# A vision tower's expert tiles: late tiles in pairs, weights copied four tiles ahead, two dump blocks

## What was changed

Tiles 12 to 43 are taken in twos. For a pair TensorE turns the rows of both tiles, the second into bank 6 (`turn_rows` with `b=6`), and runs the 64-row matmuls of both tiles in one block (`low_pair`); the 128-row matmuls of each tile (`up_top`) follow, with the `down` of the pair before between them. In every tile the 64-row matmuls now come ahead of the 128-row ones. There are four `w1f` buffers, and VectorE copies a tile's weights four tiles ahead. `rows_in` also copies a row's gate weight and id out of `xq` into `gid`, so that `xq` can be loaded again as soon as its rows are turned and copied, where it had to wait for the scaling. Tiles without rows use two dump blocks in turn, and the scatter of such a tile doesn't wait for that of the empty tile before it.

```diff
         XP = 4 * NPAD
+        W1N = F + F // 2 + KH
+        with nc.sbuf_tensor("w1f2", [P, W1N], fp32) as w1f2, nc.sbuf_tensor("w1f3", [P, W1N], fp32) as w1f3:
+            pass
         xpar = sb("xpar", [P, XP])
         resid = sb("resid", [P, NT * D])
         XHI, XLO, XHL, XH1 = range(4)
...
             pass
-        W1N = F + F // 2 + KH
         w1x = sb("w1x", [P, E, W1N])
-        w1f = [sb(f"w1f{v}", [P, W1N]) for v in range(2)]
-        sb("w1_rest", [P, WB - (E + 2) * W1N - 48])
+        w1f = [sb(f"w1f{v}", [P, W1N]) for v in range(2)] + [w1f2, w1f3]
+        sb("w1_rest", [P, WB - (E + 2) * W1N - 288])
         NX, KH0 = 4, 2
         XE = KF * W2T
         xin = [wb[:, n * XE:(n + 1) * XE].rearrange("p (k t) -> p k t", k=KF) for n in range(NX)]
...
                 def load_rows(t, u):
                     row = sp.value_load(rowtab[0:1, t:t + 1] if isinstance(t, int) else rowtab[0:1, bass.ds(t, 1)],
-                                        min_val=0, max_val=E * REGION)
+                                        min_val=0, max_val=E * REGION + P)
                     sp.dma_start(xq[u][:, :], queue[bass.ds(row, P), :]).then_inc(xq_in[u], 16)
                 def next_rows(t):
-                    sp.wait_ge(y_scaled, t - U + 3)
+                    sp.wait_ge(xt_ready, t - U + 2)
                     load_rows(t, t % U)
                 def pad_rows(e0, e1):
                     for e in range(e0, e1):
                         row = sp.value_load(padtab[0:1, e:e + 1], min_val=e * REGION, max_val=e * REGION + NTOK)
-                        sp.dma_start(queue[bass.ds(row, P), :], padrow[:, :]).then_inc(pad_w, 16)
+                        sp.dma_start(queue[bass.ds(row, P), :], padrow[0][:, :]).then_inc(pad_w, 16)
                 sp.wait_ge(tables, 1)
                 for p in range(2):
...
                 for t in range(9, NEARLY):
                     next_rows(t)
-                sp.wait_ge(pad_w, 16 * (E + 1))
+                sp.wait_ge(pad_w, 16 * (E + 2))
                 sp.wait_ge(tables, 3)
                 for p in range(2):
                     sp.wait_ge(scat[p], 64 * ((NIT + 1 - p) // 2))
                 with sp.Fori(NEARLY // U, NLOOP) as i:
                     for u in range(U):
-                        sp.wait_ge(y_scaled, i * U + (u + 3 - U))
+                        sp.wait_ge(xt_ready, i * U + (u + 2 - U))
                         load_rows(i * U + u, u)
-                sp.wait_ge(w_acc0, 16)
+                sp.wait_ge(w_acc0, 32)
                 for j in range(2):
                     sp.wait_ge(acc_w[j], 16 * NIT)
                 sp.wait_ge(added, NTILE + U)
...
                         act.wait_ge(y_full, t - 1)
                     for c in range(KH):
                         last = nc.scalar.activation(hidt[v][:, c, :], bank[1 + 2 * v + c % 2][:, c // 2 * P:(c // 2 + 1) * P], ACT.Gelu,
-                                                    bias=w1f[v][:, F + F // 2 + c:F + F // 2 + c + 1])
+                                                    bias=w1f[u % 4][:, F + F // 2 + c:F + F // 2 + c + 1])
                     last.then_inc(gelu_done, 1)
                 def scale(t, u):
                     act.wait_ge(y_added, t + 2)
                     act.wait_ge(added, t + 1)
                     nc.scalar.activation(yout[u][:, :], ysum[u % 2][:, :], ACT.Copy,
-                                         scale=xq[u][:, D:D + 1]).then_inc(y_scaled, 1)
+                                         scale=gid[u][:, 0:1]).then_inc(y_scaled, 1)
                 act.dma_start(wtok[:, 0:KH0, :], tok_wt[:, 0:KH0, :]).then_inc(head_w, 16)
...
                 for t in range(3, NEARLY):
                     gelu(t + 1, t + 1)
                     scale(t, t % U)
+                gelu(NEARLY + 1, NEARLY + 1)
                 def body(i, more=True):
                     for u in range(U):
-                        if u < U - 1 or more:
-                            gelu(i * U + (u + 1), u + 1)
                         scale(i * U + u, u)
+                        if u < U - 2 or more:
+                            gelu(i * U + (u + 2), u + 2)
                 with act.Fori(NEARLY // U, NLOOP - 1) as i:
                     body(i)
...
                     link(nc.vector.scalar_tensor_tensor(rowf[:, n], tif[:, n], done[:, 0:1], before[:, n], ALU.add, ALU.subtract))
                     link(nc.vector.tensor_tensor(rowf[:, n], rowf[:, n], used[:, n], ALU.mult))
                     link(nc.vector.scalar_tensor_tensor(rowf[:, n], et[:, n], float(REGION), rowf[:, n], ALU.mult, ALU.add))
+                    link(nc.vector.tensor_scalar(held, tii[:, n], 1, None, ALU.bitwise_and))
+                    nc.vector.tensor_scalar(used[:, n], used[:, n], -1.0, float(P), ALU.mult, ALU.add)
+                    link(nc.vector.tensor_copy(heldf, held))
+                    link(nc.vector.tensor_tensor(heldf, heldf, used[:, n], ALU.mult))
+                    link(nc.vector.tensor_tensor(rowf[:, n], rowf[:, n], heldf, ALU.add))
                     nc.vector.tensor_copy(rowtab[:, late], rowf[:, n])
                     nc.vector.memset(same[:, 0:1], 0.0)
                     nc.vector.tensor_scalar(held, tii[:, NEARLY - 1:NTILE - 1], 2, None, ALU.arith_shift_right)
                     link(nc.vector.tensor_tensor(same[:, 1:NLATE], et[:, 1:NLATE], et[:, 0:NLATE - 1], ALU.is_equal))
-                    link(nc.vector.tensor_tensor(same, same, used[:, n], ALU.mult))
-                    nc.vector.tensor_scalar(same, same, 16.0 / P, -16.0, ALU.mult, ALU.add)
+                    nc.vector.tensor_scalar(same, same, 16.0, -16.0, ALU.mult, ALU.add)
                     link(nc.vector.tensor_scalar(heldf, held, 16.0, None, ALU.mult))
                     link(nc.vector.tensor_tensor(held, heldf, same, ALU.subtract))
                     link(nc.vector.tensor_scalar(before[:, n], et[:, n], float(E - 1), None, ALU.min))
...
                 def w1_in(t, u):
                     e = dve.value_load(exptab[0:1, t:t + 1] if isinstance(t, int) else exptab[0:1, bass.ds(t, 1)],
                                        min_val=0, max_val=E - 1)
-                    if not isinstance(t, int) or t >= 2:
-                        dve.wait_ge(gelu_done, t)
-                    nc.vector.tensor_copy(w1f[u % 2][:, :], w1x[:, :, :].rearrange("p e n -> p (e n)")[:, bass.ds(e * W1N, W1N)]).then_inc(w1_ready, 1)
-                def rows_in(t, u):
+                    if not isinstance(t, int) or t >= 4:
+                        dve.wait_ge(gelu_done, t - 2)
+                    nc.vector.tensor_copy(w1f[u % 4][:, :], w1x[:, :, :].rearrange("p e n -> p (e n)")[:, bass.ds(e * W1N, W1N)]).then_inc(w1_ready, 1)
+                def rows_in(t, i, u, b=0):
                     v = u % 2
                     dve.wait_ge(xt_full, t + 1)
-                    nc.vector.tensor_copy(x0[v][:, :], bank[0][:, 0:P])
-                    nc.vector.tensor_copy(x1[v][0:D1, :], bank[0][0:D1, P:2 * P])
-                    nc.vector.tensor_copy(x1[v][D1:P, :], bank[0][0:D1, P:2 * P]).then_inc(xt_ready, 1)
-                    if not isinstance(t, int) or t >= 2:
-                        w1_in(t, u)
+                    dve.wait_ge(xq_in[u], i * 16 + 16)
+                    if not isinstance(t, int) or t >= 4:
+                        dve.wait_ge(y_scaled, t - 1)
+                    nc.vector.tensor_copy(gid[u][:, :], xq[u][:, D:D + 2])
+                    nc.vector.tensor_copy(x0[v][:, :], bank[b][:, 0:P])
+                    nc.vector.tensor_copy(x1[v][0:D1, :], bank[b][0:D1, P:2 * P])
+                    nc.vector.tensor_copy(x1[v][D1:P, :], bank[b][0:D1, P:2 * P]).then_inc(xt_ready, 1)
                 def add_bias(t, i, u):
                     e = dve.value_load(exptab[0:1, t:t + 1] if isinstance(t, int) else exptab[0:1, bass.ds(t, 1)],
                                        min_val=0, max_val=E - 1)
-                    dve.wait_ge(xq_in[u], i * 16 + 16)
                     dve.wait_ge(added, t + 1)
-                    nc.vector.tensor_copy(idx[u][:, :], xq[u][:, D + 1:D + 2])
+                    nc.vector.tensor_copy(idx[u][:, :], gid[u][:, 1:2])
                     dve.wait_ge(y_full, t + 1)
                     dve.wait_ge(y_scaled, t + 1)
                     nc.vector.tensor_tensor(ysum[u % 2][:, :], bank[y_bank(t)][:, 0:D],
...
                     if t == 6:
                         late_tables()
                     add_bias(t, t // U, t % U)
+                w1_in(NEARLY + 2, NEARLY + 2)
+                w1_in(NEARLY + 3, NEARLY + 3)
                 def body(i, more=True):
-                    for u in range(U):
-                        if u < U - 2 or more:
-                            rows_in(i * U + (u + 2), u)
-                        add_bias(i * U + u, i, u)
+                    for u in range(0, U, 2):
+                        if u == 0:
+                            rows_in(i * U + 2, i, 2)
```

(124 more changed lines are left out.)

## The program it belongs to

```python
def _L0_ffn_ref(x, gate_w, gate_b, w1, b1, w2, b2):
    ...
    gate_probs = jax.nn.softmax(x_flat @ gate_w + gate_b, axis=-1)
    topk_probs, topk_idx = jax.lax.top_k(gate_probs, TOP_K)
    topk_probs = topk_probs / jnp.sum(topk_probs, axis=-1, keepdims=True)
    h = jax.nn.gelu(jnp.einsum('nc,ech->neh', x_flat, w1) + b1[None], approximate=False)
    expert_out = jnp.einsum('neh,ehc->nec', h, w2) + b2[None]
    sel = jnp.take_along_axis(expert_out, topk_idx[:, :, None], axis=1)
    combined = jnp.sum(topk_probs[:, :, None] * sel, axis=1)
h = _L0_tok_ref(x, L0_tok_W, L0_tok_b)
h = concatenate(class token, h)
h = h + _L0_attn_ref(_layernorm(h, axis=-1), ...)
h = h + _L0_ffn_ref(_layernorm(h, axis=-1), ...)
```

## Baseline

| | |
|---|---|
| time, median of 3 runs | 551.54 us (549.98 to 552.58) |
| the profiled execution's own time | 551.03 us |
| its span | 549.3 us |
| PE busy | 529.1 us (96%) |
| PEld busy | 499.2 us (91%) |
| DVE busy | 342.2 us (62%) |
| ACT busy | 257.0 us (47%) |
| POOL busy | 184.4 us (34%) |
| granted TensorE clock, mean | 0.993 |

### Profiler output for the unedited kernel

One profiled execution on the slowest core, in us unless ns is written; L12 is line 12 of the kernel. 1 busy time (PEld: TensorE's weight loads), 2 busy tenths in 40 slices (PEclk: granted clock), 3 DMA queues, 4 the chain that ended last, 5 costly groups with the idle time before them and its releaser, 6 DMA issues.

```text
span 549.3 us, 13734 instructions
## 1 busy us (share of the span) xinstructions
PE 529.1 (96%) x4707; PEld 499.2 (91%) x4708; DVE 342.2 (62%) x1007; ACT 257.0 (47%) x671; POOL 184.4 (34%) x211
## 2 busy tenths in 40 slices
PE   8999999999999999999999999899999999999991
PEld 7989989999999999999999988889999999999981
DVE  3896778686776867697876785564444444444430
ACT  1453355555555445555455454344444444444440
POOL 6332100142414142241414145753333333333332
PEclk9999999999999999999999999999999999999997
DMA  8872191010101010110104531343232223232221
GB/s 325 203 280 85 30 298 30 7 27 19 30 12 33 7 34 16 24 29 20 34 7 108 216 130 32 73 89 45 45 53 43 43 41 46 42 45 42 45 30 14
DMA packets 31307, 37.51 MB, mean 68 GB/s; under 512 B 8442, under 2 KB 27160, under 8 KB 30744
## 3 DMA queue, kind: packets, MB, share of 16 engines
q1 hardware_dynamic: 18714, 23.46, 15.0%
q0 software_dynamic: 11968, 8.09, 10.9%
q10 hardware_dynamic: 576, 5.31, 2.6%
HBM read 25.93 MB, written 10.83 MB: 67 GB/s over the span
## 4 chain that ended last, share of the span: by engine, by line
PE 82%; DVE 9%; DMA 3%; issue 2%; ACT 2%; DVEq 1%; POOL 0%; SPq 0%; POOLq 0%; ACTq 0%
PE bank L1299 15%; PE bank L1124 12%; PE bank L1281 10%; PE bank L1100 8%; PE bank L1218 7%; PE bank L1286 6%; PE bank L1140 5%; PE bank L1203 4%; PE bank L1159 4%; PE bank L1191 4%; PE bank L1152 2%; DVE rinv L794 1%; DVE pr L797 1%; DMA out<-yout,idx 1%; DMA wb<-in_tok_wt 1%
## 5 line engine op out<-in xcount | busy, mean ns | idle before, releaser
L480 POOL DMA_INDIRECT out<-yout,idx x44 | 70.5, 1602 | 117.7 <-ACT yout L611 60.6
L604 ACT ACTIVATE hidt<-bank,w1f 128x128 f32<-128x128 f32 x264 | 73.1, 375 | 66.5 <-PE bank L1286 66.5
L1299 PE MATMUL bank<-w2s,hidt 128*128 x528 | 97.4, 334 | 0.8 <-DVE ysum L959 0.8
L1299 PEld LDWEIGHTS bank<-w2s,hidt 128*128 128x128 f32 x528 | 84.7, 190 | 6.1 <-issue 1.2
L432 POOL DMA_INDIRECT queue<-xr,sli x44 | 63.5, 1443 | 64.5 <-issue 62.4
L1124 PE MATMUL bank<-xpar,wpq 128*128 128x222 f32 (+1 forms) x660 | 83.0, 279 | 0.3 <-issue 0.2
L1124 PEld LDWEIGHTS bank<-xpar,wpq 128*128 128x128 f32 (+1 forms) x660 | 76.7, 191 | 1.9 <-ACT qk L561 0.5
L959 DVE TENSOR_TENSOR ysum<-bank,b2s 128x192 f32<-128x192 f32 x44 | 15.7, 358 | 97.6 <-PE bank L1299 97.4
L1281 PE MATMUL bank<-x,w1f 128*128 128x128 f32 x528 | 66.3, 275 | 0.4 <-DVE pr L782 0.4
L1281 PEld LDWEIGHTS bank<-x,w1f 128*128 128x128 f32 x528 | 62.5, 192 | 0.7 <-issue 0.6
L561 ACT COPY qk<-bank 128x444 f32<-128x444 f32 x66 | 35.0, 530 | 56.0 <-PE bank L1124 55.9
(11 more groups left out here) (185 smaller groups left out, 806.9 us busy)
## 6 DMA issues: line engine op xcount, KB each, us to landing
wb<-in_xt SPq DMA_DIRECT2D x10, 666.0 KB, 7.0
xq<-queue SPq DMA_DIRECT2D x44, 97.0 KB, 2.0
w1x<-in_w SPq DMA_DIRECT2D x1, 3072.0 KB, 11.9
w2s<-in_w ACTq DMA_DIRECT2D x1, 2880.0 KB, 10.3
out<-h SPq DMA_DIRECT2D x21, 83.2 KB
w2s<-in_w ACTq DMA_DIRECT2D x1, 1728.0 KB, 6.6
w1x<-in_w SPq DMA_DIRECT2D x6, 256.0 KB, 11.0
wb<-in_w_qkv SPq DMA_DIRECT2D x1, 1152.0 KB, 10.1
```

The source lines that it names most:

```text
L480: nc.gpsimd.indirect_dma_start(out=acc[:, :], out_offset=bass.IndirectOffsetOnAxis(idx[u][:, :], 0), in_=yout[u][:, :], in_offset=None, bo ...
L604: last = nc.scalar.activation(hidt[v][:, c, :], bank[1 + 2 * v + c % 2][:, c // 2 * P:(c // 2 + 1) * P], ACT.Gelu, bias=w1f[v][:, F + F // ...
L1299: last = mm(bank[y_bank(t)][:, 0:D], hidt[u % 2][:, k, :], w2_f[:, bass.ds(e * (KH * D) + k * D, D)], start=(k == 0), stop=(k == KH - 1))
```

## On the chip

Change in run time: -1.5%.

| | before | after |
|---|---|---|
| time, median of 4 runs | 550.76 us (549.78 to 552.58) | 542.65 us (541.67 to 543.74) |
| ratio to before | | 0.985, 95% interval 0.9813 to 0.9886 |
| span of the profiled execution | 549.3 us | 541.5 us |

The change takes 8.1 us off; 4.1 were forecast. The first `down` of an expert tile starts 1 us later in the profiled execution of after than in that of before. Timeline of TensorE and GpSimd in the kernel before: the first `down`, that of tile 11, that of tile 43, the last scatter.

A forecast was written before the change was run, and what follows sets the result against it. The prediction took TensorE to bound the loop over the late tiles. Gains of 1.3 (loop), 1.7 (end) and 1.1 us (earlier row loads) summed to 4.1 us, giving 547.4 us, range 543.5 to 551.5.

The forecast's parts named there:

- The price of a switch: Loop over late tiles: entering and leaving a 64-row block costs 0.24 us; 15 pairs save at most 3.6 us.
- The stall of the low block: Loop: each pair's low block waits 0.1 to 0.2 us for the second tile's copies, leaving about 1.3 us gain.
- The end: Last scatter: with two dump blocks it can start at 539.85 instead of 541.51, 1.7 us less.
- The prediction's count: Tiles at the end: about 37 full and some four partly filled leave the last tiles empty.
- The earlier loads: Row loads: starting them earlier should remove the one wait of 1.1 us before a transpose.
- The slower case: Loop: VectorE's weight copies and bias adds stall each pair 0.7 us, losing about 7 us; time 555; chance of slower 0.11.

## Review

### Why the prediction was wrong

The main cause of the gain is that two tiles share one block of 64-row matmuls (a low block). With the two blocks set apart again, and nothing else changed, the kernel took 547.7 us instead of 542.65, and a pair 9.22 us instead of 8.83. Two tiles had taken 9.15 us before the change. The gain splits into 5.2 us in the loop, 1.8 us behind the last `down` (the second projection of the experts), and 1.7 us before the loop; the starts of the two profiled executions differ by 1.0 us the other way. The forecast for these three was 1.3, 1.7 and 1.1 us, so nearly all of the miss is in the loop.

- **The price of a switch: this step failed.** The prediction put 0.24 us on entering and leaving a low block, because that is the idle time between the weight loads, and called 3.6 us for 15 pairs the most that the loop could gain. The run with the blocks apart measured 0.39 us per block, 5.9 us for 15 pairs. The idle gaps don't hold the whole price: between blocks without a switch the next load starts 0.09 us before the last one ends (in after a 128-row block's loads run from 478.02 to 479.44, the next `down` starts at 479.35), and a switch loses that overlap too. It could have been read from starts. Before, the 128-row block took 1.54 us from its first load to that of the low block behind it; ahead of a `down` it takes 1.33, so entering costs 0.21. A low block of 12 passes took 0.87 us to the next block and one of 24 takes 1.57, so 12 passes are 0.70 and leaving costs 0.17. The sum is 0.38. That is the price behind a 128-row `up` block, as before the change; with the blocks apart the second low block follows a `down`, where the gaps alone are 0.34. The Trainium skill, page "TensorEngine Tiling (Array Packing)", section "Tiling Modes", says that changing the tiling mode drains the engine; the traces agree that a switch costs time of its own, and give the 0.39 us; they don't show a drain as such.
- **The stall of the low block: right in cause, over-sized.** The prediction expected the low blocks of a pair to wait 0.1 to 0.2 us for the second tile's copies. With the copies of gates and ids taken out of the way a pair fell by 0.07 us. So 0.39 less 0.07 is 0.32 per pair, and the traces show 9.15 to 8.83. Taking the work in twos gives nothing beyond that, nor do weights copied four tiles ahead: with the blocks apart, and all else of the change kept, the pair was 0.07 us longer than two tiles before, the size of this stall.
- **Low rows ahead of the others: no part of it.** Tiles 4 to 11 use the new order but no pairs. Between two `down` in after, 385.43 and 390.00, lie 4.57 us, as between 386.16 and 390.73 before.
- **The end: right in size, but more hangs on it.** The forecast was 1.7 us for the scatter that no longer waits; the last scatter starts 1.81 us closer to the last `down`. With the wait alone put back the kernel took 546.6 us, 3.6 us more by the ratios. Of these 3.0 lie at the end, where the last five scatters then follow one another at 4.5 us each and TensorE, now at 4.42 us for a tile instead of 4.57, hides less of them. Without this part the end would have become 1.2 us longer than before the change (7.06 us from the last `down` to the last scatter, 5.88 before), and the loop's gain smaller by that. The prediction's count, about 37 full tiles and some four partly filled, can't hold as it stands, since 4736 rows are 37 tiles only if all are full; that the scatters of the last tiles do wait for one another with the wait put back shows what it needed, that these tiles are empty.
- **The earlier loads: right in cause, under-sized.** The one wait of 1.1 us was forecast to go; the stretch up to tile 11 lost 1.7 us. With the loads of tiles 4 to 11 late again, two waits of 1.38 and 0.39 us came back, and that stretch took 59.82 us instead of 57.52 (59.21 before).
- **The slower case did not occur.** VectorE's weight copies and bias adds were to stall each pair by 0.7 us. In the pair read, the weight copy (473.75 to 474.52) ends just as the copies of the turned rows begin, 0.71 us behind the start of the transposes. With the blocks apart it ended 1.06 us ahead of them and they began 0.70 us behind, so it holds up nothing.

What the prediction left unpriced is that early freeing of the row buffers is a condition for the pairs. With the loop's loads late again the kernel took 614.48 us: the transposes of a pair's second tile wait 2.4 to 2.8 us for their rows in 14 of 15 pairs, and the granted clock falls to 1.2 GHz behind such a wait, to a mean of 0.84 and 0.89 in stretches of the loop. In that run's trace the loop takes 70.9 us longer: 37.2 are waits for rows, 13.1 idle time behind them, ahead of the next `down`, and some 21 are added by the lower clock.

What stays open: how the 0.07 us of the stall shows in the time, which the runs don't resolve, and what the 13.1 us of idle time behind the late rows are, for which the trace shows no releaser. The late loads in the loop were run once.

### What to carry to other kernels

Price a switch between kinds of work on TensorE from start to start, a block ahead of a switch against the same block without one, and not by the idle gaps. When a loop gets faster, look for the chains that it was hiding, here the scatters behind the last tile, and see whether the buffers come free soon enough for the new order.

### What the runs showed of the hardware

- Entering and leaving a block of 64-row matmuls among 128-row ones costs 0.39 us (by the run that adds one block per pair). The gaps between weight loads show less: 0.34 us around that block, and 0.24 of 0.38 around a block of the kernel before.
- Scatter-adds of 128 rows with 192 fp32 that wait for one another take 4.5 us each, of which 3.4 to 3.5 us lie between the start and the landing.
- With a wait of about 2.5 us in every pair of 13.8 us (`down` at 485.09 and 498.93) the granted clock, averaged over stretches of 30 us in the loop, was 0.84 and 0.89; without the wait it was 1.00. It stayed at 1.00 through the wait shown and was 0.50 (1.2 GHz) from 492.7 to 495.5 us, in the work behind it.
